# Mixing tiles and the projection ahead of the next chunk's products at a block's end, with a wait for each Silu

### What is the reference?

```python
xn = layernorm(x)
# mixer (Mamba2): chunked scan
zxbcdt = xn @ W_in.T                       # z, xBC, dt
dt = softplus(dt + dt_bias)
xBC = silu(conv_b + causal_conv4(xBC))     # x (512 channels), B (64), C (64)
y = chunked_ssd(x, dt, -exp(A_log), B, C) + x * D
y = y * silu(z)
y = y * rsqrt(mean(y * y) + EPS) * norm_w
# mixing: eight factors of 256 x 256, summed ahead of time into one matrix
mixed = einsum('btd,rde->bte', xn, factors) / sqrt(8) + bias
x = x + y @ W_out.T + mixed                # "projection" and "mixing tiles"
# second layer: attention and experts on layernorm(x)
```

### Which lines change?

In the last step of a block (c = 3, 7 and 11), TensorE does all four mixing tiles of a later block (only c = 3 and 7 have them) and the projection of the chunk before, and then the products of the next chunk. These wait for the Silus of B and C, and each transpose of x for the Silu of its own tile, where all waited for all. VectorE takes the four mixing tiles and adds the projected rows ahead of the next chunk's rows and weights, GpSimd does the scale of those rows before its next product, and ScalarE does the exponential of dt one place earlier.

```diff
+def projects_first(c):
+    return c % CH == CH - 1 and c + 1 < NC
+
@@ def slots(c, place)
-        out += {(3, 1): s["mix"][:2], (3, 2): s["mix"][2:]}.get((j, place), [])
+        out += {(3, 1): s["mix"]}.get((j, place), [])
@@ GpSimd
+                if projects_first(c):
+                    y_scale(c - 1)
                 if c + 1 < NC:
                     off_rows(c + 1)
-                if c >= 1:
+                if c >= 1 and not projects_first(c):
                     y_scale(c - 1)
@@ ScalarE
+                if j == CH - 1 and b + 1 < NB and c < NC:
+                    dt_exponential(b + 1)
                 taken(slots(c, 2))
                 if tr2_ahead(c):
                     second_high(c - 2)
-                if j == CH - 1 and b + 1 < NB and c < NC:
-                    dt_exponential(b + 1)
@@ VectorE
                 if beyond and j == 3:
-                    for t in range(2):
+                    for t in range(CH):
                         mixed_rows(b + 1, t)
+                    dt_size(b + 1)
+                if projects_first(c):
+                    row_done(c - 1)
                 fills(c, 1)
@@
                     chunk_weights(c + 1)
-                if beyond and j == 3:
-                    for t in range(2, CH):
-                        mixed_rows(b + 1, t)
-                    dt_size(b + 1)
@@
-                if 0 <= c - 1 < NC:
+                if 0 <= c - 1 < NC and not projects_first(c):
                     row_done(c - 1)
@@ TensorE, chunk_front(n)
-                pe.wait_ge(xc_ready, (XT + 2) * (b + 1))
+                pe.wait_ge(xc_ready, (XT + 2) * b + 3)
                 wait(pe, cb_ready, n)
-                wait(pe, x_done, n - 2)
+                wait(pe, x_done, n - 1 if projects_first(n - 1) else n - 2)
...
                 for k in range(KI):
+                    if n % CH == 0:
+                        pe.wait_ge(xc_ready, (XT + 2) * b + 4 + k)
@@ projected(c)
-                pe.wait_ge(cb_ready, min(c + 3, NC))
-                if c + 2 >= NC:
+                pe.wait_ge(cb_ready, c + 2 if projects_first(c + 1) else min(c + 3, NC))
+                if c + 2 >= NC or projects_first(c + 1):
                     pe.wait_ge(x_done, c)
@@ TensorE, the loop over c
                 own_rows(OWN_ROWS.get((c, 1), []))
+                if projects_first(c):
+                    projected(c - 1)
                 if c + 1 < NC:
                     chunk_front(c + 1)
@@
-                if 0 <= c - 1 < NC:
+                if 0 <= c - 1 < NC and not projects_first(c):
                     projected(c - 1)
```

### Where does the old version spend its time?

How to read it: one execution, slowest core, us unless ns; L and a number is a source line. 1 busy time by engine, 2 the same in 40 slices (tenths; PEclk the granted TensorE clock), 3 DMA queues, 4 the chain that set the end, 5 groups by cost and what they waited for, 6 DMA issues and landing times. The chain is left out here.

```text
span 431.1 us, 9118 instructions; the slowest of 8 cores (424.7 to 431.1 us)
## 1 busy us (share of the span) xinstructions
PE 390.5 (91%) x3284; PEld 310.5 (72%) x3284; DVE 300.5 (70%) x670; ACT 223.6 (52%) x468; POOL 204.5 (47%) x242
## 2 busy tenths in 40 slices
PE   4999678987999997999969899979899999999996
PEld 1767566866888786887757778747678877787784
DVE  3798449997677995779744664687667677777633
ACT  2346643528644376453674323365256666665653
POOL 9330333694354543745647764163134554545430
PEclk9799899999899998999969999997799999999999
DMA  7930000000000000000000000041112222222000
GB/s 191 329 97 15 0 2 0 2 2 0 2 2 0 3 0 2 2 2 0 2 2 2 2 1 2 2 144 65 39 37 75 76 73 75 75 76 78 34 4 24
DMA packets 7791, 16.54 MB, mean 38 GB/s; under 512 B 1219, under 2 KB 4164, under 8 KB 7620
## 3 DMA queue, kind: packets, MB, share of 16 engines
q1 hardware_dynamic: 7600, 15.93, 11.9%
q10 hardware_dynamic: 148, 0.04, 0.1%
HBM read 15.70 MB, written 0.26 MB: 37 GB/s over the span
## 5 line engine op out<-in xcount | busy, mean ns | idle before, releaser
L1905 ACT ACTIVATE probs<-psum 128x512 f32<-128x512 f32 (+1 forms) x80 | 44.2, 554 | 39.9 <-PE psum L1769 22.6
L210 DVE TENSOR_REDUCE part_max<-psum 128x1 f32<-128x512 f32 (+1 forms) x80 | 49.0, 632 | 20.2 <-PE psum L197 15.7
L1685 POOL TENSOR_TENSOR ex_lo<-ex_raw,ex_hi 128x768 fp32r<-128x768 f32 x22 | 41.2, 1873 | 44.2 <-ACT ex_hi L1877 44.1
L898 DVE SCALAR_TENSOR_TENSOR conv<-pre,small,conv 128x512 f32<-128x512 f32 x60 | 52.1, 920 | 0.5
L554 POOL TENSOR_TENSOR scan<-scan,decay 128x512 f32<-128x512 f32 x16 | 27.4, 1714 | 42.7 <-DVE scan L983 42.7
L104 PE MATMUL psum<-stage 128*128 128x512 f32 (+1 forms) x80 | 34.0, 425 | 3.0 <-DVE stage L880 2.4
L745 ACT ACTIVATE scan<-psum 128x512 f32<-128x512 f32 x32 | 19.1, 598 | 31.9 <-PE psum L1303 31.7
L105 PE MATMUL psum<-stage 128*128 128x512 f32 (+1 forms) x80 | 31.8, 398 | 0.0
L106 PE MATMUL psum<-stage 128*128 128x512 f32 (+1 forms) x80 | 31.8, 398 | 0.0
L1379 PE MATMUL psum<-wo,y_gated 128*128 128x256 f32 x128 | 31.5, 391 | 0.0
L1702 POOL TENSOR_TENSOR h_lo<-gated,h_hi 128x256 fp32r<-128x256 f32 x22 | 16.2, 737 | 32.1 <-ACT h_hi L1953 32.0
(11 more groups left out here) (286 smaller groups left out, 1155.6 us busy)
## 6 DMA issues: line engine op xcount, KB each, us to landing
ex_raw<-in_experts SPq DMA_DIRECT2D x22, 384.0 KB, 3.2
scan<-in_factors SPq DMA_DIRECT2D x1, 2048.0 KB, 16.3
x<-in_u SPq DMA_DIRECT2D x3, 512.0 KB, 17.8
xc<-in_w_xbc SPq DMA_DIRECT2D x1, 640.0 KB, 9.0
zs<-in_w_zdt SPq DMA_DIRECT2D x1, 520.0 KB, 6.9
x<-in_u SPq DMA_DIRECT2D x2, 256.0 KB, 3.9
wo<-in_w_out SPq DMA_DIRECT2D x1, 512.0 KB, 19.6
k_parts<-in_w_own SPq DMA_DIRECT2D x1, 274.0 KB, 6.0
```

Source lines behind the costliest of these rows:

```text
L210: nc.vector.tensor_reduce(s.part_max[:, p % 2, sp % SPH, first // BANK:first // BANK + 1], s.psum[:, MAX_BANKS[u], 0:w], AX, ALU.max).then ...
L898: nc.vector.scalar_tensor_tensor(conv[:, n, :], pre[:, n, w:w + BLK], conv_w[:, n, w:w + 1], conv[:, n, :], ALU.mult, ALU.add).then_inc(co ...
L1685: nc.gpsimd.tensor_tensor(w_lo[:, e % WRING, :], w_raw[:, e % RAWS, :], w_hi[:, e % WRING, :].bitcast(F32), ALU.subtract).then_inc(w_lo_re ...
L1905: nc.scalar.activation(probs[:, n % PRING, 0:w], psum[:, B_S + n % 2, 0:w], ACT.Exp, scale=float(DH) ** -0.5).then_inc(prob_ready, 1)
```

### What were the times without the change?

| | us |
|---|---|
| time before, median of 3 runs | 431.77 (429.62 to 432.83) |
| the profiled execution | 432.8 |
| its span on the slowest core | 431.1 |
| spans of the 8 cores | 424.7 to 431.1 |
| PE busy | 390.5 (91%) |
| DVE busy | 300.5 (70%) |
| ACT busy | 223.6 (52%) |
| POOL busy | 204.5 (47%) |

### Faster or slower?

| | before | after |
|---|---|---|
| time, median, us | 432.28 (4 runs) | 426.66 (426.36 to 427.05, 4 runs) |
| the profiled execution, us | 432.8 | 426.57 |
| span of the slowest core, us | 431.1 | 424.8 |
| spans of the 8 cores, us | 424.7 to 431.1 | 420.5 to 424.8 |

A forecast was written before the change was run, and what follows sets the result against it. TensorE was taken to bound the kernel where the change acts: 2.3 us at each of two boundaries and about 2.4 at the third, 7.0 in sum, less 1.1 for new waits: 431.8 - 5.9 = 425.9 us, between 422.5 and 429.5.

The forecast's parts named there:

- TensorE's gap at a block's end could be filled: Three block ends: TensorE's waits for the last Silu, 7.8 us in all, get filled with work that stood behind them.
- What filling is worth there: First two boundaries: 2.3 us saved at each, of the 8.8 us to the next chunk's back.
- 1.5 us of rearranged work: First two boundaries: products start 2.5 us later but with 4.05 us less behind them, so 1.5 us saved at each.
- 0.8 us for a clock that stays up: First two boundaries: without a long gap TensorE's clock should stay up, an estimate of 0.8 us more at each.
- the projection ahead adds 1.2 us at each boundary: Block ends: moving the projection ahead takes its 1.89 us from behind the products, less 0.7 for the bank.
- The bank's wait: Block ends: products write the projection's bank, so they wait for VectorE to empty it, taken as 0.7 us.
- new waits: Behind the products, which now follow ScalarE and VectorE closely: 1.1 us taken off the sum of 7.0 us.
- the third boundary gives 2.4 us: After chunk 11: gap of 3.31 us shrinks by 1.89 less 0.7, slow projection gives 1.26 back, about 2.4 us.
- waiting for each Silu counts at most at the third boundary: Block ends: waiting for each Silu alone matters only at the third; at the first two the Silus are done.
- the gain reaches the end: Whole kernel: all cores do this work and TensorE also bounds the attention that follows, so 5.9 us reach the end.

### Why was the prediction right in its time and wrong in its terms?

The prediction was 425.9 us, from 422.5 to 429.5, worked out from 431.77 before; measured were 426.66 beside 432.28. The main cause of the 5.6 us is the move of the mixing tiles at the first two block boundaries: they and the projection no longer stand in line behind ScalarE's late emptying of a bank. With that move alone (and the places of their taking and of dt's exponential on VectorE and ScalarE, which belong to it), the projection left behind and all Silus waited for at once, the kernel took 426.26 us, a ratio of 0.9872 as with the whole change, and the stretch from chunk 3's skip products to chunk 4's fell from 16.65 to 13.8 us.

**That TensorE's gap at a block's end could be filled.** Right. Its waits for the Silus, 7.8 us, are gone after the change, and the first two boundaries fell from 16.65 to 14.6 us: 2.05 us each, forecast was 2.3.

**What filling is worth there.** The prediction gave each of these boundaries 1.5 us of rearranged work and 0.8 us for a clock that stays up, a term for which it had no row. That second term was wrong. On core 7 the first boundary ran at full clock even before, and its stretch took the same 16.65 us as on core 0, where the granted clock from 99 to 115 us was 0.89 (core 7, then core 0):

```profile
99.00:115.00 16.00, 11.80 (x100) 9.82 (x99) 10.31 (x34) 12.43 (x20) 5.55 (x8) 1.00 0.00 1
```

```profile
99.00:115.00 16.00, 13.18 (x101) 11.29 (x100) 10.48 (x33) 12.70 (x21) 5.83 (x7) 0.89 0.00 1
```

The timeline of the kernel before on that core shows what the sum had missed:

```profile
98.18 1.05 PE L1338 MATMUL psum<-xc,skip_diag 128*128 128x128 f32 x8
...
106.12 0.49 PE L1322 MATMUL psum<-cT,bT 128*128 128x128 f32 x2 [2.21 <-ACT xc L729]
...
108.16 1.28 ACT L745 ACT_TABLE_LOAD   x1
...
109.46 0.60 ACT L745 ACTIVATE scan<-psum 128x512 f32<-128x512 f32 x1
...
109.95 0.27 ACT L710 ACTIVATE key_pj<-psum 128x128 f32<-128x128 f32 x1
110.28 0.39 PE L1227 MATMUL psum<-bias_rows,ones 128*128 128x264 f32 x1 [1.38 <-ACT key_pj L710]
...
111.24 1.89 PE L1379 MATMUL psum<-wo,y_gated 128*128 128x256 f32 x8
...
112.97 0.38 PE L1301 MATMUL psum<-never,ident_b 128*128 128x512 bf16 x1
```

There is a second wait behind the first: the fourth mixing tile uses the ring bank of the key and value rows, and ScalarE takes these only after its gate Silus, the table load and an exponential. On core 4, at the low clock, that wait was 0.28 us (on the weight load), because slow matmuls filled the time; here it was 1.38. On both, one tile and the projection stood behind ScalarE's take, and the next segments started 112.97 - 109.46 = 3.51 us after the exponential did (3.62 on core 4). With the tiles ahead and the projection behind the products, both are done by then, and the segments start 110.30 - 109.65 = 0.65 us after it (core 4 of the changed kernel with the projection put back):

```profile
98.36 1.05 PE L1345 MATMUL psum<-xc,skip_diag 128*128 128x128 f32 x8
...
109.65 0.60 ACT L751 ACTIVATE scan<-psum 128x512 f32<-128x512 f32 x1
...
110.30 0.39 PE L1306 MATMUL psum<-never,ident_b 128*128 128x512 bf16 x1 [1.00 <-ACT scan L751]
```

That is 2.86 us less, and the stretch fell by 16.65 - 13.8 = 2.85 us. ScalarE itself came no earlier: its exponential starts 109.46 - 98.18 = 11.28 us behind chunk 3's skip products before, and 109.65 - 98.36 = 11.29 us after. So it is only what stood behind it that went. The Trainium skill (ScalarE: Activation LUTs, What ACT_TABLE_LOAD costs) counts about 1283 ns for a load and about 1380 ns more for draining, at every switch of table set. The load's row here shows 1.28 us, and the exponential starts 1.30 us after the load did, so the trace agrees with the load and shows no draining.

**That the projection ahead adds 1.2 us at each boundary** (its 1.89 us less 0.7 for the bank). The bank's wait was right, 0.67 us; the gain was wrong in sign at the first two. With the projection put back behind the products, chunk 3 to 4 and 7 to 8 took 13.8 us in place of 14.6. Ahead, it puts the products behind VectorE's adding of the projected rows (0.67 us of wait), and these put VectorE's mask, weights and second normalization behind them, for which TensorE then waits 1.30 us. The prediction named these new waits and took 1.1 us off the whole for them; they cost more than the projection's place gave.

**That the third boundary gives 2.4 us.** Wrong: it gave 0.2 us, less than cores of one kernel differ there (24.5 to 25.9 us before). From chunk 11 to 13 the changed kernel takes 14.1 + 10.9 = 25.0 us, and with the third boundary's order left as before 15.6 + 9.6 = 25.2; its time was then 427.06 us. The forecast shortened the one gap and took the slow projection as gone, with nothing slow in its place. Behind it stood two waits for ScalarE, 1.78 and 1.14 us, which the earlier projection only opened up, and the slow stretch moved one chunk on. With 13 matmuls of no use to the result in these gaps the granted clock between 212 and 232 us went from 0.83 to 1.00, the two stretches to 22.9 us, and the kernel to 424.2 us (ratio to the kernel before 0.9808, 0.9789 to 0.9827). So 2.1 us were lost to the fall from 2.4 to 1.2 GHz behind short gaps; with the clock up this boundary gives 25.2 - 22.9 = 2.3 us, near the forecast. The clock doesn't always fall there: in the changed kernel without the wait for each Silu, three of eight cores kept 1.00 through gaps of 1.48, 1.12 and 1.14 us and took the same 22.9 us with nothing added. The Trainium skill (TensorE: Matmul & The Clock Gate, What's actually happening) describes the lower clock as the default state, from which activity releases the engine. The trace with the added matmuls agrees, as their results are used by nothing and the clock stayed up.

**That waiting for each Silu counts at most at the third boundary.** Right for the first two: that wait alone, in the kernel before, left their stretches at 16.64 us or made them 18.3, and taking it out of the changed kernel left them at 14.6. Without it the third boundary lost nothing either, 13.3 to 14.1 us and 9.6 to 10.7. That kernel still took 427.93 us, 1.3 more than the changed one, with a last part of 176.9 us on its slowest core in place of 175.3; why that part was longer isn't known.

**That the gain reaches the end.** On the slowest core it did, and a part that nobody forecast came on top. From the slowest core before (431.1 us) to the slowest after (424.8 us):

| us | before | after | gain |
|---|---|---|---|
| to chunk 3's skip products | 99.93 | 99.32 | 0.6 |
| chunk 3 to 4, and 7 to 8 | 33.42 | 29.24 | 4.2 |
| chunk 11 to 13 | 24.99 | 25.03 | 0.0 |
| end, from chunk 15's skip products | 176.88 | 175.31 | 1.6 |

The remaining stretches are equal within 0.1 us. The first row is no gain of the change, as it lies ahead of it: over all kernels and cores chunk 3's skip products started between 97.1 and 100.3 us. So 4.2 of the 6.3 us between these two spans are the change's own, and 1.6 us lie in the attention, whose code is the same. There the granted clock from 280 to 300 us was 0.83 on the slowest core before and 0.91 after:

```profile
280.00:300.00 20.00, 17.14 (x127) 12.62 (x125) 16.41 (x36) 11.43 (x24) 9.62 (x15) 0.83 0.35 112
```

```profile
280.00:300.00 20.00, 15.97 (x158) 11.84 (x156) 17.28 (x44) 12.85 (x26) 9.90 (x8) 0.91 0.38 120
```

Over all kernels and cores this last part took between 172.4 us, where the clock stayed up, and 177.0. The metric is the slowest of eight cores, so it sees the long ones. In these two executions the change made the longest shorter but long ones commoner: before, five of the eight cores took 172.4 to 172.5 us, after only one, and the other seven took 175.0 to 175.7. So on the mean core chunk 15 starts 4.7 us earlier (253.2 to 248.6), but the median core's span fell by only about 2 us (425.9 to 423.8). Whether this comes from where the change puts the start of the attention wasn't tested and stays open.

The forecast of 5.9 us thus met the measured 5.6 in part by luck: the stretches that the change touches gave 4.2 us, a third boundary counted at 2.4 gave nothing, and the last part of the slowest core made up for it.

### What carries over to other kernels?

When a wait is to be filled, look at what the engine would wait for next: here the wait for the Silus had a second one behind it, for a bank that ScalarE empties late, and what paid (2.85 us at each of two boundaries) was moving the work that stood behind both. Moving more work ahead isn't free: the projection came with a bank to be emptied first, and put a chain on VectorE behind it. Where TensorE idles several times in a few microseconds, look at the granted clock behind the gaps before counting what was saved.

### What did the runs show of the hardware?

Short gaps can cost what one long gap did. After idle times of 0.67, 1.78 and 1.14 us within 6 us, eight skip products took 1.91 us in place of 1.05; with matmuls in the last two gaps they took 1.05 (core 0), the stretch from chunk 12 to 13 took 9.60 us on all eight cores in place of up to 11.0, and the kernel was 2.5 us faster than the changed one. Gaps of this size don't decide it alone: in the changed kernel without the wait for each Silu, three cores went through 1.48, 1.12 and 1.14 us with the granted clock at 1.00, and core 3 through 1.48, 1.12 and 0.66 with a fall to 0.83 as a mean over 20 us. And a falling clock need not cost anything: at the first boundary of the kernel before, cores with and without it took the same 16.65 us, since the slow matmuls ran in time that TensorE would have waited for ScalarE.
